# Where the constant half of a causal polynomial attention is added: column sums of values on GpSimd in place of matmuls, with three smaller edits

### Which function is being tuned?

```python
q = proj(Wq) * d ** (-0.5);  k = proj(Wk);  v = proj(Wv)      # 16 heads of 64
s = jnp.einsum('bhqd,bhkd->bhqk', q, k)
attn = 1.0 + s + 0.5 * s * s
attn = jnp.where(causal, attn, 0.0)
o = jnp.einsum('bhqk,bhkd->bhqd', attn, v)
z = jnp.sum(attn, axis=-1, keepdims=True) + EPS
y = (o / z).transpose(0, 2, 1, 3).reshape(b, t, dim) @ Wo.T
x = _layernorm(x + y)
# then an int8 FFN: each row of x quantized by its largest absolute value
x = _layernorm(x + (x_q @ weight_q.T) * x_scale * weight_scale + bias)
```

### What was edited?

Block sums of values are now made with the values as weights and a small staircase of ones as the moving data, so they come out one per partition, and five float32 numbers per head pair and chunk are kept. GpSimd adds them to each step's outputs after ScalarE has copied those out of PSUM; the constant matmuls at the start of each step, and the wait for the sums there, are gone. Transposes of the quantized rows work on half columns. The sums z of the last step no longer travel through DRAM: a float32 matmul with a selection matrix spreads them over partitions, and VectorE adds the epsilon, inverts and multiplies; the constant part of those sums is put in by two small matmuls ahead of them. For the last two tiles the small operations of both layer norms are merged into fewer. Some of the planner's assumed durations change, so the order of the work may too.

```diff
-            put("vector", ready, 1.4, 1, ("sums",) + of, freed)
+            put("vector", ready, 0.25, 1, ("sums",) + of, freed)
         elif kind == "A":
             put("vector", ready, 0.8, 1, ("resid1",) + of, lambda t: (freed(t), resid1(*of, t)))
         elif kind == "T":
             put("scalar", ready, 1.05, 1 if of[0] < NT - 2 else 0, ("integers",) + of, freed)
             put("vector", ready, 1.3, 2, ("bias",) + of)
+        elif kind == "B":
+            put("vector", max(ready, at[("add", NK - 1)]), 1.5, 0, ("norm_v", NK - 1),
+                lambda t: (freed(t), at.update({("norm", NK - 1): t})))
...
-        of = to_sum[:1 if i == n - 1 else 2]
+        of = to_sum[:min(Z_TILES, n - i)]
         del to_sum[:len(of)]
         form("quarters of columns")
         o.add(o.tensor, "zsums", *of)
-        pe["now"] += UNIT_US
+        pe["now"] += UNIT_US * len(of) / (1 if g == 0 else 2)
...
         if which == "a":
-            put("scalar", ready, 0.6 if wide else 0.4, 0, ("spill_a", kk))
+            put("scalar", ready, 0.6 if wide else 0.4, 0, ("spill_a", kk),
+                lambda t: put("gpsimd", max(t, at[("sums", GROUPS[g][0] // 512, kk % NP // 4)]),
+                              1.4 if wide else 0.8, 0, ("add", kk)))
         else:
-            put("vector", ready, 0.72 if wide else 0.45, 0, ("spill_b", kk), gather)
+            put("vector", ready, 0.72 if wide else 0.45, 0, ("spill_b", kk), gather if kk < NK - 1 else None)
...
-        put("vector", ready, 1.75, u, ("moments1", a, b),
+        put("vector", ready, 1.75 if b - a == 2 else 1.4, u, ("moments1", a, b),
             lambda t: put("scalar", t, 0.35, 0, ("root1", a, b),
-                          lambda t: put("vector", t, 1.9, u, ("scales", a, b),
+                          lambda t: put("vector", t, 1.9 if b - a == 2 else 1.4, u, ("scales", a, b),
...
+    posts.insert(0, Job(("B",), 1, lambda: there(("spill_b", NK - 1))))
...
+        def add(kk):
+
+            b, nq, p = o.buffer[kk][0], width(kk), kk % NP
+            q0 = GROUPS[kk // NP][0]
+            c, n = q0 // 512, nq // 128
+            at = p * 5 + q0 % 512 // 128
+            ov = osb[b][:, 0:nq].rearrange("p (a w) -> p a w", a=n)
+            lane.wait_ge(s_spill_a, nth["spill_a", kk])
+            lane.wait_ge(s_sums, nth["sums", c, p // 4])
+            gpsimd.tensor_tensor(ov, ov, vsum[c][:, at:at + n, None].broadcast_to([128, n, 128]),
+                                 ALU.add).then_inc(s_add, 1)
...
         def norm(kk):
             b = o.buffer[kk][0]
             lane.wait_ge(s_zb[b], 32 * z_use[kk])
-            lane.wait_ge(s_spill_a, nth["spill_a", kk])
+            lane.wait_ge(s_add, nth["add", kk])
             place_free(lane, kk)
             gpsimd.tensor_tensor(place_of(kk), osb[b][:, 0:512], rzb[b][:, :], ALU.mult).then_inc(s_norm_g, 1)
 
...
         def block_sums(n, j, c, part):
+
+            p = part * 4 + j
             bk = fb[groups[n][1]]
-            lo, hi = part * 4 * VB, (part + 1) * 4 * VB
-            end = 5 if c else 4
             if j == 0:
                 bank_wait(n)
                 lane.wait_ge(s_cst, 16)
-            if j < 4:
-                kt = 4 * c + j
-                lane.wait_ge(s_values, nth["values", c, j, part])
-                m = by_columns(bk, sel, 63 - j, vx[:, kt * VROW + lo: kt * VROW + hi], j == 0, j == end - 1)
-            else:
-                lane.wait_ge(s_sums, nth["sums", c - 1, part])
-                m = by_columns(bk, fold, 0, bs[(c - 1) % 2][:, lo:hi], False, True)
-            if j == end - 1:
+            for k in range(4):
+                lane.wait_ge(s_values, nth["values", c, k, part])
+                m = by_columns(bk[:, j * 5: j * 5 + 5], vx, (4 * c + k) * VROW + p * VB,
+                               later[:, 3 - k: 8 - k], k == 0, k == 3)
+            if j == 3:
                 m.then_inc(s_filled, 1)
...
-                m = tensor.transpose(pt[:, j * 128:(j + 1) * 128], xq[t % 2][:, j * 128:(j + 1) * 128], ident)
+                for r in (0, 64):
+                    m = tensor.transpose(pt[r:r + 64, j * 128:(j + 1) * 128],
+                                         xq[t % 2][:, j * 128 + r: j * 128 + r + 64], ident, tile_position=(0, r))
...
+        def spread_sums(n):
+
+            bank_wait(n)
+            lane.wait_ge(s_spread, 32)
+            lane.wait_ge(s_spill_b, nth["spill_b", NK - 1])
+            tensor.matmul(fb[groups[n][1]][:, 0:256], spread_sel[:, :], rzb[o.buffer[NK - 1][0]][:, 0:256],
+                          start=True, stop=True).then_inc(s_filled, 1)
...
-                lane.wait_ge(s_sums, nth["sums", c, p // 4])
                 if kk:
                     lane.wait_ge(s_spill_a, nth["spill_a", kk - 1])
                 else:
                     attention_may((6,))
...
-                for r in (0, 64):
-                    tensor.matmul(ob[r:r + 64, 0:nq], bs[c % 2][:, p * VB + r: p * VB + r + 64],
-                                  step[:, q0 % 512: q0 % 512 + nq], start=True, stop=False,
-                                  tile_position=(0, r))
             for j, (kt, qo, w, col) in enumerate(subs):
                 lane.wait_ge(s_values, nth["values", kt // 4, kt % 4, p // 4])
                 for ab in range(2):
                     r = ab * 64
                     at = kt * VROW + p * VB + r
                     m = tensor.matmul(ob[r:r + 64, qo:qo + w], vx[:, at:at + 64],
-                                      u[:, ab * 512 + col: ab * 512 + col + w], start=False,
+                                      u[:, ab * 512 + col: ab * 512 + col + w],
+                                      start=(i == 0 and j == 0),
                                       stop=(i == n - 1 and j == len(subs) - 1), tile_position=(0, r))
...
+                if g * NP + p == NK - 1 and i == 0:
+                    lane.wait_ge(s_spread, 32)
+                    lane.wait_ge(s_spill_b, nth["spill_b", NK - 2])
+                    for r in (0, 32):
+                        z_started.append((g, p, r))
+                        tensor.matmul(zb[r:r + 1, 0:256], ones, spread_row[:, :], start=True, stop=False,
+                                      tile_position=(0, r))
...
         def sums(c, part):
-            lo, hi = part * 4 * VB, (part + 1) * 4 * VB
-            dst = bs[c % 2]
-            bk = own("S", c, part)
-            if c >= 2:
-                lane.wait_ge(s_outputs, outputs_done[(c - 1) * NP - 1])
-                lane.wait_ge(s_filled, filled("S", c - 1, part))
-            vector.tensor_copy(dst[:, lo:hi], bk[:, 0:hi - lo]).then_inc(s_sum_hi, 1)
-            lane.wait_ge(s_sum_hi, nth["sums", c, part])
-            vector.tensor_tensor(dst[64:128, lo:hi], bk[64:128, 0:hi - lo], dst[64:128, lo:hi],
-                                 ALU.subtract).then_inc(s_sums, 1)
+            bk = own("S", c, part)[:, 0:20].rearrange("p (a w) -> p a w", a=4)
+            dst = vsum[c][:, part * 20:(part + 1) * 20].rearrange("p (a w) -> p a w", a=4)
+            if c == 0:
+                vector.tensor_scalar(dst, bk, 0.5, None, ALU.mult).then_inc(s_sums, 1)
+                return
+            past = vsum[c - 1][:, part * 20:(part + 1) * 20].rearrange("p (a w) -> p a w", a=4)[:, :, 4:5]
+            lane.wait_ge(s_sums, nth["sums", c - 1, part])
+            vector.scalar_tensor_tensor(dst, bk, 0.5, past.broadcast_to([128, 4, 5]),
+                                        ALU.mult, ALU.add).then_inc(s_sums, 1)
...
+        def last_norm():
+
+            bk = own("B")
+            b, nq = o.buffer[NK - 1][0], width(NK - 1)
+            link(vector.tensor_scalar(rzb[b][:, 0:nq], bk[:, 0:nq], EPS_Z, None, ALU.add))
+            linked()
+            link(vector.reciprocal(rzb[b][:, 0:nq], rzb[b][:, 0:nq]))
+            lane.wait_ge(s_add, nth["add", NK - 1])
+            place_free(lane, NK - 1)
+            linked()
+            vector.tensor_tensor(place_of(NK - 1), osb[b][:, 0:nq], rzb[b][:, 0:nq], ALU.mult).then_inc(s_norm_v, 1)
+
         def norm(kk):
+            if kk == NK - 1:
+                last_norm()
+                return
...
+        def one_moments1(t):
+
+            m, q = (t, t + 1), MSQ(t, t + 1)
+            link(vector.tensor_scalar(M1(*m), S1a(*m), S1b(*m), INV1024, ALU.add, ALU.mult))
+            linked()
+            link(vector.tensor_scalar(q, M1(*m), M1(*m), -1.0, ALU.mult, ALU.mult))
+            lane.wait_ge(s_square1, nth["square1", t])
+            linked()
+            vector.tensor_scalar(V1(*m), SQ(*m), INV1024, q, ALU.mult, ALU.add).then_inc(s_moments1, 1)
+            lane.wait_ge(s_lowest, nth["lowest", t])
+            link(vector.tensor_tensor(D1(*m), M1(*m), MN(*m), ALU.subtract))
+            linked()
+            link(vector.tensor_scalar(MX(*m), MX(*m), M1(*m), D1(*m), ALU.subtract, ALU.max))
+
         def moments1(a, b):
             lane.wait_ge(s_highest, max(nth["highest", t] for t in range(a, b)))
```

(118 more changed lines are left out.)

11 lines of the change are left out of this document (4 added, 7 removed).

### Where does the old version spend its time?

The page is one execution under the profiler, slowest core; times in us unless marked ns, Lnnn a source line. Parts: engine busy times, 40 slices in busy tenths (PEclk is TensorE's granted clock), DMA queues, the critical chain, the costliest instruction groups (busy, mean ns, idle before and its releaser), DMA issues.

```text
span 590.4 us, 15032 instructions; the slowest of 8 cores (582.5 to 590.4 us)
## 1 busy us (share of the span) xinstructions
PE 532.7 (90%) x5436; PEld 242.3 (41%) x5436; DVE 324.8 (55%) x731; ACT 351.3 (60%) x454; POOL 76.5 (13%) x124
## 2 busy tenths in 40 slices
PE   2989999998899999999899999999899999898533
PEld 0556644443344444343344434344343444344221
DVE  0113456632577667644767487534768645555565
ACT  0210065555556567576677678877869898997012
POOL 9512000422410122120100000000000000000000
PEclk9999999999899999999999999999999899999757
DMA  7999993349730459355302310220004003200201
GB/s 107 156 162 160 196 167 80 91 120 146 185 57 20 126 105 139 67 134 133 59 22 90 92 37 21 93 91 19 13 12 154 21 19 97 77 12 21 81 0 72
DMA packets 32136, 50.93 MB, mean 86 GB/s; under 512 B 11200, under 2 KB 13248, under 8 KB 32064
## 3 DMA queue, kind: packets, MB, share of 16 engines
q0 software_dynamic: 14976, 31.46, 30.2%
q1 hardware_dynamic: 17088, 18.51, 10.1%
HBM read 61.13 MB, written 8.52 MB: 118 GB/s over the span
## 4 chain that ended last, share of the span: by engine, by line
PE 60%; DMA 20%; DVE 6%; issue 5%; SPq 3%; ACT 3%; POOL 1%; DVEq 0%; ACTq 0%; POOLq 0%
PE fb L1051 27%; PE ps L1148 10%; PE ob L1179 8%; DMA zscr<-rz 7%; DMA zg<-rzb 6%; PE zb L1209 6%; DMA slot<-xT 4%; PE ps L1051 4%; DMA rzb<-zscr 3%; ACT u L1266 2%; PE ob L1051 1%; PE ob L1171 1%; SPq L919 1%; PE fb L1120 1%; PE zb L1051 1%
## 5 line engine op out<-in xcount | busy, mean ns | idle before, releaser
L1266 ACT ACTIVATE u<-ps 128x1024 f16<-128x1024 f32 (+2 forms) x288 | 268.6, 976 | 116.0 <-PE ps L1148 114.1
L1179 PE MATMUL ob<-u,vx 128*64 128x256 f16 (+3 forms) x864 | 105.4, 309 | 0.2 <-DVE u L1366 0.2
L1148 PE MATMUL ps<-qT,kT 64*128 64x256 f16 (+3 forms) x864 | 97.5, 304 | 3.6 <-ACT u L1266 3.2
L1051 PE MATMUL fb<-slot,wr 128*64 128x512 f16 x512 | 68.7, 381 | 1.4 <-DVE x L1405 1.4
L1051 PE MATMUL fb<-wo_sb,slot 128*64 128x512 f16 x448 | 64.2, 386 | 4.6 <-POOL slot L986 3.8
L1366 DVE SCALAR_TENSOR_TENSOR u<-u,cst_sb 128x256 f16<-128x256 f16 (+1 forms) x88 | 48.3, 555 | 31.1 <-ACT u L1266 30.4
L1051 PE MATMUL fb<-wf_sb,xqT 128*64 128x512 f16 x464 | 60.9, 381 | 1.8 <-DVE qT L1342 1.4
L1209 PE MATMUL zb<-u,cst_sb 128*1 128x256 f16 (+3 forms) x864 | 61.1, 300 | 1.5 <-DVE rzb L1375 1.5
L1179 PEld LDWEIGHTS ob<-u,vx 128*64 128x64 f16 x864 | 40.6, 109 | 44.6 <-issue 30.7
L1051 PE MATMUL fb<-wv_sb,slot 128*64 128x512 f16 x416 | 52.4, 380 | 0.0
L1279 ACT ACTIVATE junk<-x 128x1024 int8<-128x1024 f32 x32 | 33.8, 1058 | 30.9 <-DVE x L1405 20.7
(11 more groups left out here) (123 smaller groups left out, 547.7 us busy)
## 6 DMA issues: line engine op xcount, KB each, us to landing
x<-x_tok POOLq DMA_DIRECT2D x16, 512.0 KB, 4.5
out<-x SPq DMA_DIRECT2D x16, 512.0 KB, 3.5
rzb<-zscr SPq DMA_DIRECT2D x48, 128.0 KB, 2.9
slot<-xT POOLq DMA_DIRECT2D x16, 256.0 KB, 18.6
wr<-wk POOLq DMA_DIRECT2D x16, 256.0 KB, 8.7
wr<-wq POOLq DMA_DIRECT2D x16, 256.0 KB, 4.4
wk_sb<-wk POOLq DMA_DIRECT2D x8, 256.0 KB, 14.2
wv_sb<-wv POOLq DMA_DIRECT2D x8, 256.0 KB, 33.4
```

What stands on the lines that cost most here:

```text
L1051: m = tensor.matmul(bk[r:r + 64, :], src[:, at + r: at + r + 64], moving, start=start, stop=stop, tile_position=(0, r))
L1148: m = tensor.matmul(pt[:, ab * 512 + col: ab * 512 + col + w], kT[r:r + 64, p * T + kt * 128: p * T + (kt + 1) * 128], qT[r:r + 64, at + q ...
L1179: m = tensor.matmul(ob[r:r + 64, qo:qo + w], vx[:, at:at + 64], u[:, ab * 512 + col: ab * 512 + col + w], start=False, stop=(i == n - 1 an ...
L1266: scalar.activation(dst, src, AF.Square, bias=RSQRT2, scale=RSQRT2).then_inc(s_square, 1)
```

### What were the times without the change?

| | before |
|---|---|
| time, median of 3 runs (lowest to highest) | 591.91 us (589.35 to 592.74) |
| the profiled execution: its time, its span | 591.96 us, 590.4 us |
| spans of the eight cores | 582.5 to 590.4 us |
| TensorE matmuls busy | 532.7 us (90%) |
| VectorE busy | 324.8 us (55%) |
| ScalarE busy | 351.3 us (60%) |
| GpSimd busy | 76.5 us (13%) |
| mean granted TensorE clock, by core | 0.968 to 0.978 |

### What was expected?

The prediction took TensorE to be the limit in attention. It summed 4 us from attention, 4 from the earlier last norm and 1.5 from merged operations, less 1 for planner order, to reach 583.5 us, range 578 to 589.

### Did it help?

New time over old: 0.976, so faster.

The kernel after takes 577.45 us (median of 4 runs, 575.38 to 578.22) beside 591.48 us for the kernel before on the same chip: a ratio of 0.976, with a 95% interval from 0.972 to 0.980, or 14.0 us.

A forecast was written before the change was run, and what follows sets the result against it.

The forecast's parts named there:

- both places of the gain: Attention and the end of the kernel: 4 us from attention, 4 plus 1.5 us from the end.
- Attention: Attention steps on TensorE: about 6 us gained from constants and block sums, 4 kept as transposes issue twice as many instructions.
- Constants: Attention, TensorE: removing 24 constant matmul pairs of 512 columns and 16 of 256 takes away 7.7 us.
- the step that failed: Attention, block sums on TensorE: 32 steps at 0.3 to 0.4 us, about 11 us, replace 38 pairs worth 9.1 us.
- the turns: Transposes on TensorE, where a 128-row load with a short matmul costs about 0.08 us; half-column loads may cost half.
- one premise: End: output projections still start at the norm of the step before the last, at 548.2 us.
- the earlier last norm: End: last step's norm ready by about 547 us instead of 554.66, so the first tile finishes about 4 us earlier.
- merged operations: End, chain behind the first of the last tiles: merging small operations takes out about 1.5 us more.
- the deduction: Whole kernel: 1 us taken off the gain for a planner order that fits less well.
- the rival: GpSimd queue: 40 adds, about 45 us, delay weight loads and norms; TensorE idles, about 597 us; chance of slower 0.06.

### Why the time fell further than predicted

The change was forecast at 583.5 us (578 to 589) from 591.9, 8.5 us less; measured were 577.45 us, 14.0 us less, just under the range. The direction and both places of the gain were right. Attention was put at 4 us, less 1 for the order of the work; it and what comes before it (the front) gave 9.1 us. The figures below are means over the cores of a kernel, which vary less than its slowest core.

**The main cause.** Two things make the kernel faster. In attention, constant matmuls and long block sums are gone: with both put back into the changed kernel, in its own order, a core's mean span rises from 570.6 to 582.1 us, by 11.5 us. At the end, the stretch behind the last attention matmul fell from 47.5 to 40.6 us, by 6.9 us. The front's own fall was about 3.5 us smaller than those 11.5 us, and that is put down to the rest of the change, its order first; no run divides it. (The 3.5 us are what is left over: that 11.5 + 6.9 - 3.5 comes near the 15.1 us by which the mean span fell is no proof of them.)

**Constants: the time they held was right, their worth was not.** The forecast took 7.7 us off the path. They held TensorE for 7.1 us. Left out of the kernel before they gave 4.8 us of a core's span, put back into the kernel after they cost 4.2 us. A TensorE that is busy for 116.8 of 120 us still has waits between its matmuls: when the constants were left out of the kernel before, its idle time grew by 2.0 us, and the matmuls that stayed held it 1.2 us longer.

**Block sums: the step that failed.** The forecast priced a step of eight short matmuls at 0.35 us, from the turns, and had block sums cost TensorE 11 us in place of 9.1 us. In the trace they hold it for 5.4 us, 0.17 us a step, in place of 8.9: in a run the starts of a pair lie 3 ns apart and those of two pairs 28 ns. (The Trainium skill, page "TensorE: Matmul & The Clock Gate", section "Wait — 56ns, not 53.3ns?", says that start to start never falls below about 25 ns however few the columns. From pair to pair the trace agrees, with 28 ns; the two matmuls of a pair, on different halves of the columns, start 3 ns apart, and there the measurement decides.) But that error alone doesn't explain the miss: with every one of them made twice the span rose by only 0.4 us. What the forecast left out of its sum altogether was VectorE's side of the same block sums. Two operations of 0.69 us became one of 0.18 us, eight times over. VectorE is busy only 55% of the span, so I gave that nothing; put back alone, the two operations cost 5.4 us. They stand between TensorE and the bank that it wants next: TensorE's waits for these sums grew from 4.1 to 8.6 us, and between the ninth and the 25th step its lower clock level showed for 6.8 us a core in place of 0.4. How much they cost in the order of the kernel before stays open: there TensorE waits only 0.9 us for them.

**The end: right, a little low, with one premise wrong.** The forecast was 4 us for the earlier last norm and 1.5 us for merged operations, 5.5 us in all, and it had the output projections still start at the norm of the last step but one, where it had been. The trip through DRAM put back cost 3.0 us and the unmerged operations 0.8 us. The norm of the last step but one did not stay: it is ready 1.6 to 2.2 us after the last attention matmul, where it took 4.8 us. Before, VectorE did a residual and the final step of two finished tiles ahead of it, 1.5 us of which is the final step, and the next operation of the last step's DRAM trip stood behind both. That is a matter of order, and one run shows what such an order is worth: the kernel before, without its constants and planned anew, has neither edit at the end, its norm is ready after 1.2 to 2.2 us, and its end takes 44.5 us in place of 47.5. These 3.0 us match the 3.1 us that the forecast didn't have; as it is another order than that of the changed kernel, the match is an estimate and not a measured share.

**The order of the work: the deduction was a coin's toss.** One microsecond was taken off for an order that fits less well. The loss in the front is put at about 3.5 us, most plainly the new 4.03 us wait at 105.9 us and the lower clock level behind it, and by the estimate above about 3 us came back at the end. In the kernel before without constants, a new order of unchanged instructions cost 9.0 us, 12 us in the front less 3 us at the end; in the kernel after another one changed 0.5 us.

**GpSimd: the rival did not come.** The 40 adds on GpSimd were to hold up the weight loads and norms in the same queue, for 597 us. They take 1.04 us (512 columns) or 0.63 us (256), 35 us in all, and no wait of TensorE in attention names GpSimd on any core. Before, some did: 2.8 us a core, for a norm that GpSimd makes. What the end of these waits is worth was not tried by itself.

### What carries over to other kernels?

Price a removed operation on each engine that had a part in it, and for the engine that is not the limit ask whether the limiting one waits for its result: 11 us off VectorE at 55% busy was worth as much here as 7 us off a TensorE that was the limit. What left the full engine's queue was worth 60 to 70% of what it had held. When a change alters a planned order, put the removed work back in the new order, and read the stages one by one: without that, a loss of about 3.5 us from the order in one stage and a gain of about 3 us in another stay hidden behind a gain of 15 us.

### What was not expected of the hardware?

A reciprocal of 128x256 float32 takes VectorE 1.75 us, four times the 0.42 us of an addition of the same size just before it; with it the spread by matmul saves less than it could. A float32 matmul of 256 columns with 128x128 weights shows as two of 0.67 us together. A turn on half columns, 16 matmuls in place of 8, took 1.06 us at the lower clock level, where the whole one took 1.01 us.
